# Mixing stage of a hybrid network kernel: one inverse product on summed planes, and two frequencies per vector operation

### What is the reference?

```python
h = relu(_bn(einsum('bnc,hc->bnh', x, w1), ...))
X = jnp.fft.fft(h, axis=1, norm='ortho')
rd = jnp.diagonal(r)
idg = jnp.diagonal(i)
xr = jax.nn.relu(X.real * rd - X.imag * idg + rb)
xi = jax.nn.relu(X.imag * rd + X.real * idg + ib)
y = jnp.fft.ifft(xr + 1j * xi, axis=1, norm='ortho').real.astype(jnp.float32)
o = jnp.einsum('bnh,ch->bnc', y, w2)
```

### What was edited?

The steps are put in 17 groups: (0, 1), (2,), and 15 groups of two. VectorE, GpSimd and ScalarE work on a whole group at a time (128 x 768). `P` and `Q` lie in one tile `PQ`, rectified by one ScalarE operation (128 x 1536 for two steps). Then ScalarE negates the lower 64 partitions of `Q` in place, GpSimd adds `P` and `Q` to `S`, and TensorE makes one inverse product per step, of `S` with `dft_inv`. The negated copy `inv_q` is gone. Group 0 has no sign change and no sum; its two steps accumulate `P` alone, as before. The banks are divided anew: `ps_r` holds one group (two banks), `ps_i` two groups (four banks), `ps_d` one group (two banks). The last eight slots are stored after 4, 6 and 8 of them.

```diff
--- before.py
+++ after.py
@@ -1263,9 +1263,10 @@
     K8 = 8
     FIRST = 2
 
-    LAST_ENDS = (4,7,8)
+    LAST_ENDS = (4, 6, 8)
     N2 = 2 * DI
-    NE = 33
+    GROUPS = [(0, 1), (2,)] + [(e, e + 1) for e in range(3, 33, 2)]
+    NG = len(GROUPS)
     with ExitStack() as ctx:
         def sb(name, shape, dt=F32):
             return ctx.enter_context(nc.sbuf_tensor(name, shape, dt))
@@ -1278,47 +1279,32 @@
         dt_ = [early[:, 0:K8 * N2].rearrange("p (k n) -> p k n", k=K8) for early in (early_x, early_delta)]
         dt_.append(sb("b2_dt", [128, K8, N2]))
         fwd, inv = dft["dft_fwd"], dft["dft_inv"]
-        inv_q = sb("b2_inv_q", [128, NE, 128])
         conj = sb("b2_conj", [128, 1])
-        U, P = (early[:, K8 * N2:(K8 + 3) * N2].rearrange("p (m n) -> p m n", m=3) for early in (early_x, early_delta))
-        Q = early_bc[:, :, :, :].rearrange("p a b n -> p (a b n)")[:, 0:3 * N2].rearrange("p (m n) -> p m n", m=3)
-        ps_r = ctx.enter_context(nc.psum_tensor("b2_ps_r", [128, 3, TC], F32))
-        ps_i = ctx.enter_context(nc.psum_tensor("b2_ps_i", [128, 3, TC], F32))
+        U = early_bc[:, :, :, :].rearrange("p a b n -> p (a b n)")[:, 0:4 * N2].rearrange("p (m k n) -> p m k n", m=2, k=2)
+        PQ = sb("b2_pq", [128, 2, 2, 2, N2])
+        S = [early[:, K8 * N2:(K8 + 2) * N2].rearrange("p (k n) -> p k n", k=2) for early in (early_x, early_delta)]
+        ps_r = ctx.enter_context(nc.psum_tensor("b2_ps_r", [128, 2, TC], F32))
+        ps_i = ctx.enter_context(nc.psum_tensor("b2_ps_i", [128, 2, 2, TC], F32))
         ps_d = ctx.enter_context(nc.psum_tensor("b2_ps_d", [128, 2, TC], F32))
-        sign_set, conj_done = sem("b2_sign_set"), sem("b2_conj_done")
+        sign_set = sem("b2_sign_set")
         loaded = [sem(f"b2_loaded{q}") for q in range(4)]
         stored = [sem(f"b2_stored{q}") for q in range(4)]
         first_in = sem("b2_first_in")
-        fwd_done, inv_done = sem("b2_fwd"), sem("b2_inv")
-        u_done, v_done, p_done, q_done = (sem("b2_" + n) for n in ("u", "v", "p", "q"))
-        rectified = sem("b2_rectified")
-        biased = sem("b2_biased")
-        d_done = sem("b2_d")
+        r_done, i_done, inv_done = sem("b2_fwd_r"), sem("b2_fwd_i"), sem("b2_inv")
+        u_done, v_done, pq_done = sem("b2_u"), sem("b2_v"), sem("b2_pq_done")
+        biased, summed = sem("b2_biased"), sem("b2_summed")
+        rectified, turned, d_done = sem("b2_rectified"), sem("b2_turned"), sem("b2_d")
         block = ctx.enter_context(nc.Block())
 
-        K1 = [0, 32] + list(range(1, 32))
         SLOT = [0, 0] + list(range(1, 32))
         spec_v = spec.rearrange("g r k n b c -> g r n k (b c)")
         back_v = back.rearrange("g r n k b c -> g (r n) k (b c)")
 
-        def pair_steps(eng, step, steps_after):
-
-            for i in range(NE + steps_after):
-                step(0, i)
-
-        def behind(g, i, lag):
-
-            trip, e = (i - lag) // NE, (i - lag) % NE
-            if not 0 <= g + trip < G:
-                return None
-            return g * NE + (i - lag), g + trip, e, e % 3
-
...
         @block.scalar
         def _(act):
-
-            act.wait_ge(dft_in, 2 * 16)
             act.wait_ge(sign_set, 2)
-            nc.scalar.mul(inv_q[:, :, :].rearrange("p e m -> p (e m)"), inv[:, :, :].rearrange("p e m -> p (e m)"),
-                          conj[:, 0:1]).then_inc(conj_done, 1)
-
-            def step(g, i):
-                now = behind(g, i, 1)
-                if now:
-                    n, pair, e, m = now
-                    wait(act, q_done, n + 1)
-                    nc.scalar.activation(Q[:, m, :], Q[:, m, :], ACT.Relu)
-                    wait(act, p_done, n + 1)
-                    nc.scalar.activation(P[:, m, :], P[:, m, :], ACT.Relu).then_inc(rectified, 1)
-                now = behind(g, i, 3)
-                if now and now[2] >= 1:
-                    n, pair, e, m = now
-                    q, k = SLOT[e] // K8, SLOT[e] % K8
-                    if k == 0 and q == 3:
-
-                        act.wait_ge(stored[0], 16)
-                    wait(act, inv_done, n + 1)
-                    nc.scalar.activation(dt_[q % 3][:, k, :], ps_d[:, e % 2, 0:N2], ACT.Copy).then_inc(d_done, 1)
-                    ends = LAST_ENDS if q == 3 else (K8,)
-                    if k + 1 in ends:
-                        wait(act, d_done, pair * 32 + e)
-                        at = slice(max((end for end in ends if end <= k), default=0), k + 1)
-                        act.dma_start(back_v[pair, :, q * K8 + at.start:q * K8 + at.stop, :], dt_[q % 3][:, at, :])\
-                           .then_inc(stored[q], 16)
-
-            pair_steps(act, step, 3)
+
+            def rectify(g):
+
+                wait(act, pq_done, g + 1)
+                nc.scalar.activation(PQ[:, g % 2, :, 0:len(GROUPS[g]), :], PQ[:, g % 2, :, 0:len(GROUPS[g]), :], ACT.Relu)\
+                    .then_inc(rectified, 1)
+
+            def turn_sign(g):
+
+                wait(act, rectified, g + 1)
+                q = PQ[:, g % 2, 1, 0:len(GROUPS[g]), :]
+                nc.scalar.activation(q, q, ACT.Copy, scale=conj[:, 0:1]).then_inc(turned, 1)
+
+            def copy_out(g):
+
+                slots = sorted({SLOT[e] for e in GROUPS[g]})
+                q, k, n = slots[0] // K8, slots[0] % K8, len(slots)
+                if q == 3 and k == 0:
+                    act.wait_ge(stored[0], 16)
+                wait(act, inv_done, g + 1)
+                nc.scalar.activation(dt_[q % 3][:, k:k + n, :], ps_d[:, 0:n, 0:N2], ACT.Copy).then_inc(d_done, 1)
+                ends = LAST_ENDS if q == 3 else (K8,)
+                if k + n in ends:
+                    wait(act, d_done, g + 1)
+                    rows = slice(max((end for end in ends if end <= k), default=0), k + n)
+                    act.dma_start(back_v[0, :, q * K8 + rows.start:q * K8 + rows.stop, :], dt_[q % 3][:, rows, :])\
+                       .then_inc(stored[q], 16)
+
+            for g in range(NG + 2):
+                if g < NG:
+                    rectify(g)
+                    if g > 0:
+                        turn_sign(g)
+                if g >= 2:
+                    copy_out(g - 2)
             for q in range(4):
                 act.wait_ge(stored[q], 16 * (len(LAST_ENDS) if q == 3 else 1))
 
@@ -1377,75 +1368,102 @@
         def _(pe):
             pe.wait_ge(dft_in, 2 * 16)
 
-            def step(g, i):
-                now = behind(g, i, 0)
-                if now:
-                    n, pair, e, m = now
+            def forward(g, part):
+
+                for n, e in enumerate(GROUPS[g]):
                     q, k = SLOT[e] // K8, SLOT[e] % K8
                     pe.wait_ge(first_in if SLOT[e] < FIRST else loaded[q], 32)
-
-                    wait(pe, u_done, n - 2)
-                    wait(pe, p_done, n - 2)
-                    nc.tensor.matmul(ps_r[:, m, 0:N2], fwd[:, e, 0, :], at[:, q, k, :], start=True, stop=True)
-                    nc.tensor.matmul(ps_i[:, m, 0:N2], fwd[:, e, 1, :], at[:, q, k, :], start=True, stop=True)\
-                      .then_inc(fwd_done, 1)
-                now = behind(g, i, 3)
-                if now:
-                    n, pair, e, m = now
-                    wait(pe, rectified, n + 1)
-
-                    wait(pe, d_done, pair * 32 + (max(e, 1) - 2))
-                    od = ps_d[:, max(e, 1) % 2, 0:N2]
-                    if e == 2:
-                        pe.wait_ge(conj_done, 1)
-                    last = nc.tensor.matmul(od, inv[:, e, :], P[:, m, :], start=(e != 1), stop=(e == 1))
-                    if e >= 2:
-                        last = nc.tensor.matmul(od, inv_q[:, e, :], Q[:, m, :], start=False, stop=True)
-                    last.then_inc(inv_done, 1)
-
-            pair_steps(pe, step, 3)
+                    out = ps_i[:, g % 2, n, 0:N2] if part else ps_r[:, n, 0:N2]
+                    ins = nc.tensor.matmul(out, fwd[:, e, part, :], at[:, q, k, :], start=True, stop=True)
+                ins.then_inc(i_done if part else r_done, 1)
+
+            def inverse(g):
+
+                wait(pe, rectified if g == 0 else summed, 1 if g == 0 else g)
+                wait(pe, d_done, g)
+                for n, e in enumerate(GROUPS[g]):
+                    if g == 0:
+                        ins = nc.tensor.matmul(ps_d[:, 0, 0:N2], inv[:, e, :], PQ[:, 0, 0, n, :], start=n == 0, stop=n == 1)
+                    else:
+                        ins = nc.tensor.matmul(ps_d[:, n, 0:N2], inv[:, e, :], S[g % 2][:, n, :], start=True, stop=True)
+                ins.then_inc(inv_done, 1)
+
+            for g in range(NG + 3):
+                if g < NG:
+                    wait(pe, u_done, g)
+                    forward(g, 0)
+                    wait(pe, pq_done, g - 1)
+                    forward(g, 1)
+                if g >= 3:
+                    inverse(g - 3)
 
         @block.vector
         def _(dve):
```

(105 more changed lines are left out.)

### What does the profiler show before the change?

The page is one execution under the profiler, slowest core; times in us unless marked ns, Lnnn a source line. Parts: engine busy times, 40 slices in busy tenths (PEclk is TensorE's granted clock), DMA queues, the critical chain, the costliest instruction groups (busy, mean ns, idle before and its releaser), DMA issues. The chain is left out here.

```text
span 1142.2 us, 14573 instructions; the slowest of 8 cores (1131.4 to 1142.2 us)
## 1 busy us (share of the span) xinstructions
PE 920.1 (81%) x4558; PEld 339.7 (30%) x4558; DVE 900.8 (79%) x1225; ACT 714.0 (63%) x1401; POOL 674.8 (59%) x383
## 2 busy tenths in 40 slices
PE   1996798988988988988989885575689499879993
PEld 0331131221222222222222220010267255555541
DVE  4005999999999989989989999999756287626785
ACT  1465876786786796786786776444256255526773
POOL 2024787897887888888788789776730043300212
PEclk9997998998998998999899896575889799979995
DMA  9039679588788787978868767967285892292011
GB/s 240 8 93 231 189 197 213 156 230 204 172 228 193 194 217 190 202 194 204 205 182 218 191 172 220 235 166 194 53 274 125 191 205 84 111 183 39 1 56 56
DMA packets 82189, 191.74 MB, mean 168 GB/s; under 512 B 10544, under 2 KB 42416, under 8 KB 80800
## 3 DMA queue, kind: packets, MB, share of 16 engines
q1 hardware_dynamic: 79968, 177.00, 63.3%
q10 hardware_dynamic: 2144, 13.80, 3.2%
HBM read 155.31 MB, written 35.26 MB: 167 GB/s over the span
## 5 line engine op out<-in xcount | busy, mean ns | idle before, releaser
L935 DVE TENSOR_TENSOR_SCAN tokens<-da,hst,ps_x 128x512 f32<-128x512 f32 x384 | 468.7, 1262 | 0.2 <-POOL p L957 0.2
L769 ACT ACTIVATE da<-tokens,a_neg 128x512 f32<-128x512 f32 x384 | 255.5, 716 | 102.3 <-DVE tokens L935 72.9
L957 POOL TENSOR_TENSOR p<-tokens,early_bc 128x1024 f32<-128x1024 f32 x96 | 226.4, 2360 | 73.5 <-DVE tokens L935 68.4
L957 POOL TENSOR_TENSOR p<-tokens,c_odd 128x1024 f32<-128x1024 f32 x96 | 226.4, 2361 | 64.5 <-DVE tokens L935 58.5
L452 PE MATMUL ps_x<-dx_stack,xsel 128*128 128x512 bf16 x384 | 128.5, 421 | 100.6 <-DVE tokens L935 91.7
L927 DVE TENSOR_TENSOR ps_x<-ps_x,early_bc 128x512 f32<-128x512 f32 x192 | 122.5, 683 | 88.1 <-PE ps_x L452 88.1
L927 DVE TENSOR_TENSOR ps_x<-ps_x,b_odd 128x512 f32<-128x512 f32 x192 | 122.3, 682 | 13.0 <-PE ps_x L452 13.0
L452 PE MATMUL ps_y<-p,ysel 128*32 128x512 f32 x768 | 118.0, 686 | 1.7 <-POOL p L957 1.7
L452 PEld LDWEIGHTS ps_x<-dx_stack,xsel 128*128 128x128 bf16 x384 | 24.2, 99 | 245.0 <-DVE tokens L935 150.6
L1446 POOL TENSOR_TENSOR early_x<-early_x,early_bc 128x384 f32<-128x384 f32 x33 | 33.0, 1000 | 105.5 <-DVE early_x L1422 105.5
L452 PE MATMUL ps_pp<-early_delta,early_x 64*64 64x512 f32 (+1 forms) x756 | 90.5, 528 | 0.8 <-ACT early_delta L887 0.8
(11 more groups left out here) (198 smaller groups left out, 1648.1 us busy)
## 6 DMA issues: line engine op xcount, KB each, us to landing
tokens<-dt_rows SPq DMA_DIRECT2D x192, 512.0 KB, 6.5
dx_rows<-dx_parts SPq DMA_DIRECT2D x24, 384.0 KB, 3.2
dx_stack<-dx_rows SPq DMA_DIRECT2D x72, 128.0 KB, 4.4
dt_rows<-dt SPq DMA_DIRECT2D x96, 64.0 KB, 6.7
b_at<-spectrum SPq DMA_DIRECT2D x6, 768.0 KB, 18.8
b_dd<-spectrum_back SPq DMA_DIRECT2D x12, 384.0 KB, 12.1
dft_fwd<-in_dft ACTq DMA_DIRECT2D x1, 4224.0 KB, 19.8
early_bc<-bc_rows SPq DMA_DIRECT2D x8, 512.0 KB, 7.9
```

The costliest lines, as they stand in the source:

```text
L769: ins = nc.scalar.activation(da[:, sv % NDA, j, :], dtb[:, sv % NDT, j, :], ACT.Exp, scale=a_neg[:, 2 * sv + j:2 * sv + j + 1])
L935: ins = nc.vector.tensor_tensor_scan(h[:, s % NH, j, :], decay[:, j, :], bu[:, j, :], hst[:, 2 * s + j:2 * s + j + 1], ALU.mult, ALU.add)
L957: return nc.gpsimd.tensor_tensor(out, a, b, op)
```

### How fast was the old version?

| | |
|---|---|
| time, median of 3 runs | 1144.29 us (1143.83 to 1146.09) |
| profiled execution: its own time / span of its slowest core | 1143.95 us / 1142.2 us |
| spans of the 8 cores | 1131.4 to 1142.2 us |
| busy over the whole span | PE 81%, DVE 79%, ACT 63%, POOL 59% |
| first and last VectorE multiplication into `U` (L1422) begin | 911.5 us, 991.16 us |
| last copy of `ps_d` begins, last store is issued | 997.05 us, 997.57 us |
| output stage's first loads of the stored data are issued | 1000.10 us |

### What was expected?

TensorE bounds the mixing stage before, a ring of dependencies after; -13.7 us to the last multiplication into U, +5.6 for the tail and +0.7 for the last store give -7.4 us: 1137 us, range 1132 to 1144.

### Did it help?

About level: a run takes 0.26% less time than it did.

The changed kernel takes 0.9974 of the time before (95% interval 0.9967 to 0.9982): 1142.5 us against 1144.71 us in medians of 20 runs each, and about 3.0 us less by the ratio. The medians here are over all runs, while every ratio compares only the fast runs (16 of the 20 after the change, 18 of the 20 before), since in the slow ones the cores of a die ran at a lower granted clock. The kernel is faster, by two fifths of the 7.4 us that were forecast.

What follows compares the result with a forecast made beforehand.

Steps and rivals of the forecast that it cites:

- What bounds the stage before: Mixing stage before the change: TensorE bound, products 0.65 us apart without a gap, four products making 2.58 us per step.
- the ring: Mixing stage after: dependencies from one multiplication into U through ScalarE's copy freeing ps_d to the multiplication two groups later, 8.7 us.
- What sets the pace after: Mixing stage after: order of operations allows 4.35 us per group, TensorE waiting about a tenth; sixteen intervals about 66 us.
- What an operation costs: Mixing stage: GpSimd at most 2 x 1.0 us per operation; ScalarE 1.5 for rectification, 0.85 for sign, 0.8 for copy.
- The end of the stage: Last multiplication into U to last store: grows from 6.4 to about 12 us, for bigger operations and two more stages.
- the way to a slower kernel: Mixing stage: gaps drop TensorE's clock to about 0.75, 5.2 us per group, kernel about 1153 us; slower with chance 0.12.
- The store: Behind the mixing stage: the last store is twice as large and costs perhaps 0.7 us more.

### Why the prediction named the right direction and missed the size

The measured gain is 3.0 us (ratio 0.9974, 0.9967 to 0.9982), where 7.4 us were forecast. The main cause of the outcome: the mixing stage from its first to its last multiplication into U became 13.1 us shorter (79.50 to 66.38 us, mean of the cores), and 10.2 us of that were given back behind the last multiplication, where the way to the last store grew from 6.41 to 16.62 us. The forecast had a gain of 13.7 us in the first of these parts and 5.6 us given back in the second. So of the miss of 4.7 us (-7.4 forecast, -2.67 in the traces) 4.6 us are the end's and 0.6 us the pace's, and a cheaper last store takes 0.5 off.

- **What bounds the stage before.** The prediction said TensorE, with four products of 0.645 us in each step of 2.58 us and no gap. The trace agrees: TensorE was busy for 62.5 to 63.0 of the 63 us from 915 to 978 us on every core. With one product less but groups of one step, a step still took 2.55 us, with only 1.94 us of products in it. That was not TensorE's limit but the ring of the new order, with one bank of `ps_d`: TensorE stood idle for 0.42 us until the copy out of it was done.
- **What sets the pace after.** The prediction said a ring: combination, rectification, sign change, the copy out of the inverse banks, inverse products, next forward products, multiplication; 8.7 us for two groups of two steps. The trace has 8.87 us, and TensorE idle up to 0.66 us for that copy. With the copy put ahead of the sign change, one turn in ScalarE's order, two groups took 7.94 us and the kernel 1135.49 us (0.9926 of before, 0.9904 to 0.9947). So the ring is the cause, and not GpSimd's two operations of about 1.8 us, which were the same there.
- **What an operation costs.** Right, within 0.1 us. An operation of GpSimd on two tensors took 1000 ns for 384 columns and 1816 ns for 768, so (1816 - 1000) / 384, about 2.1 ns per column. The Trainium skill, GPSIMD Engine Reference, section Elementwise — side-by-side cycle accounting, has about 2.6 cycles per element for such an operation; at the 1.2 GHz of its specifications that is an estimate of 2.17 ns, and the trace agrees. The sign change was 0.94 us long where 0.85 were forecast, but the next operation on ScalarE started 0.84 us after it, so the ring lost nothing by it. The rectification of as many columns with a constant scale was 843 ns long, the sign change, whose scale is a column of SBUF, 935 ns, 0.09 us more (the two also differ in their function). The Trainium skill, ScalarE: Activation LUTs, section What ACT_TABLE_LOAD costs, says that each such pointer operand adds about 93 ns, and this trace agrees.
- **The end of the stage: the step that failed.** The prediction let the end grow from 6.4 to about 12 us, for bigger operations and two more stages. It grew to 16.62 us in the mean and 17.60 on the slowest core. There the last group's own operations, one behind the other at full clock, make 12.1 us, so the term was right for a group that waits for nothing. Left out were the waits and the clock: 1.24 us in which the last combination waits for the sum of two groups before, which GpSimd had queued behind a bias; 2.85 us in which the finished last sum waits for the single pair of inverse banks, still used by the group before; and 1.37 us for the last inverse products at half clock. With other banks for the last two groups, the end fell from 16.62 to 14.34 us in the mean, and the kernel took 1139.12 us. With TensorE's gaps there filled by useless products it fell to 14.88 us, the same on every core within 0.02. So both losses are shown. They overlap, as about half of the wait for the banks is the group before at half clock: on a core where that group ran at full clock the wait was 1.42 us. Both remedies together were not tried. The first wait was read from the trace and not tried by itself.
- **The clock.** The prediction named a fallen clock as the way to a slower kernel, over the whole stage. In the steady part the granted clock stayed at 1.00 in spite of gaps of up to 0.66 us. At the end of the stage it was 0.50 behind gaps of 2.6 and 1.9 us. So the mechanism was real, but it acted in the part where the sum had no term for it, and cost 1.74 us in the mean.
- **The store.** A last store twice as large was to cost 0.7 us more until the output stage's first load; it cost 0.25 us more (2.67 to 2.92).

In this design the single inverse product needed the pairing. With the sum and the single inverse product but one step per operation, the kernel took 1149.3 us (1.0043 of before, 1.0030 to 1.0057). That pairing shortens this ring per step is shown by 4.43 us for two steps in place of 5.10. With one step per operation half of the eight banks lie unused, and a version that uses them for a deeper ring was not tried; neither was pairing alone, with both inverse products.

### What carries over to other kernels?

When a pipeline is regrouped into larger operations, count its end as carefully as its pace: walk the last three groups through every shared buffer and every queue, since what overlaps in the steady part comes one behind the other there. Here that end took back about three quarters of what the pace gained (10.2 of 13.1 us).

Once the busiest engine is relieved, look for the ring that closes through the scarcest buffer, and put the operation that frees that buffer ahead of the ones that can wait. Here the copy out of `ps_d` put ahead of the sign change, one exchanged pair of operations on ScalarE, was worth more (about 5.5 us by the ratios, 7.0 by the traces) than the change itself (3.0 us).

### What did the runs show of the hardware?

At the end of the stage, on the slowest core, gaps of 2.6 and 1.9 us on TensorE were followed by products at a granted clock of 0.50, which is 1.2 GHz, while gaps of up to 0.66 us in the steady part left it at 1.00. On which products the half clock fell differed between the cores of one execution: on six cores it hit the last inverse groups or one of them (ends of 16.2 to 17.6 us), on two it hit an earlier one and cost nothing (14.87 us). The Trainium skill, TensorE: Matmul & The Clock Gate, section What's actually happening, says that the half clock is the default and activity releases it; the filled gaps, which brought every core to about 14.88 us, agree.
